# Typed messages made per node ahead of the sums, and the gathered far rows summed in four column groups

## The chip, the cores and the metric

One core of a Trainium2 chip runs the whole program in one launch. The metric is the device time in microseconds; three runs of the kernel before gave 1761.02, 1766.6 and 1767.4, median 1766.6.

## The reference

Two graph networks follow one another on 3125 nodes of 128 features and 100,000 edges sorted by destination. Each edge has a type, the argmax of four attributes.

```
x = layernorm(x + L0(x))              # 4 layers: sum over edges, three small products, two batch norms
x = layernorm(x + L1(x))
L1:  h = x
     for step in range(4):
         trans[t, n] = W_edge[t] @ h[n] + b_edge[t]        # four types
         a[d] = sum over edges e with dst d of trans[type_e, src_e]
         h = gru(a, h)                                     # W_ih, W_hh: 3 x 128 x 128 each
```

The change touches L1, the second network. Its message sum can be taken in either order: sum the h of the sources by type and multiply the four sums by the four matrices, or multiply every node by the four matrices first and sum the products.

## The kernel before, in words

**Build** (to about 270 us) turns the edge list into adjacency counts: for each unit of 64 destinations a matrix of sources (25 blocks of 128) by destinations in fp8, by type and, for the first network, over all types. The typed ones of the first 38 units go to HBM as `adjacency`; they are the *near* part, destinations 0 to 2431. Destinations 2432 to 3135 are the *far* part (22 *windows* of 32 destinations): for each the packed edges are gathered (`got_away`), at most 9 tiles of 128 edges a window. **First network** (to about 437 us): `packed_network`, its edge sum is the line L1030, products of 32 columns of weights in four column groups of the array. In its shadow VectorE makes the one-hots of the far edges (L1162): per window, tile and edge a row of 128 cells, 4 types x 32 destinations. **Middle normalise** (to 470 us): layer norm into `x_nm`, then `halves`: each value of h times 1024 as an f16 and the f16 of the rest (L1496 on ScalarE, L1468 on VectorE), stored as rows to `halves_rows` (L1351); the bias part of the sums, `a_bias`, is a product with the counts by type (L1420, copied at L1500); x is turned to `xt` (L1428, L1503).

**Second network**, `second_network`, four steps, written as a loop over pairs of steps. h lives twice: transposed in f32 in `xt`, and node by feature in `halves`, in two sets by parity of the step, so that a new one is written while the old one is read.

*Near.* Destinations are cut in chunks of 512 columns (0 to 3) and 384 (chunk 4). A tile is one chunk and one type: 25 blocks of sources x 2 halves = 50 products, L1770, accumulated in one of two banks `near_ps`. ScalarE copies each tile's sum (L1865) to `near`. After the four types `messages` multiplies by `W_edge` in f32 (L1715, each product is two records of TensorE) into `a_ps`, and VectorE adds the bias (L1954). SyncE loads the counts of a tile into `ring` (L1342), one slot by type, when the tile before in this slot is done.

*Far.* GpSimd gathers rows of `halves_rows` for window after window by indirect DMA, nine a window (L1693), into `fetched`, which has four slots (`FILL`); it begins a step when all seven pieces of rows are stored, and a slot is free when its window is summed. `away` on TensorE (L1751) sums a window: 9 tiles x 2 halves, the fetched rows (128 x 128, f16) as weights, the one-hots (128 cells, fp8) streamed, into a quarter of the bank `t_ps`. Four windows fill it, and ScalarE copies them together (L1874) to `far_near` by type; the far chunks 5 (384) and 6 (320) then take the same `messages`. `t_ps` is also used by the turns.

*Unit.* `gates` (L1725 to L1728): six f32 products a chunk. Sigmoids and tanh on ScalarE (L1883 to L1886), the mixing on VectorE (L1961 to L1982). `turn` transposes the new h on TensorE (L1738), ScalarE and VectorE write the halves (L1892, L1989), SyncE stores the rows (in its order between the loads).

*Order.* Each engine has its order written out by hand. On TensorE: after the first tile of chunk c the messages of chunk c-1, then a window, after the second tile the gates, then a window, after the third the turn, after the fourth two windows. In chunk 4 the far chunk 5 (`ASIDE`) comes along too, and windows 16 to 19 are summed behind the last tile. Windows 20 and 21, and the messages, gates and turns of chunk 4 (`BEHIND`) and of chunk 6, come in the first two tiles of the next step, whose products for blocks not known yet (`fresh`) stand last.

The end normalise runs from 1726 us to the end.

## Time and profile before

| | |
|---|---|
| median of three runs | 1766.6 us |
| profiled execution, its own time | 1758.42 us |
| its span, first to last instruction | 1756.8 us |
| TensorE products busy | 1515.8 us (86%) |
| VectorE, ScalarE, GpSimd busy | 470.8, 434.9, 832.6 us |
| 16 DMA engines | 234.67 MB, mean 134 GB/s |
| mean granted TensorE clock | 0.92 of full speed |

The page of the profile is one execution. Busy time is the union of an engine's instructions; TensorE's overlap each other, so for the cost of one in a stream the distance between starts is read, not its mean duration. In a timeline a row merges a run of one line's instructions, x50 is their count, and a bracket at the end is the idle time of the engine before the row, with what ended it. An f32 product shows as two records. The granted clock 1.00 is 2.4 GHz and 0.50 is 1.2 GHz.

### The profile page before, as it was taken

The numbers are of one execution on the slowest core, as the hardware profiler recorded it, in microseconds if no ns is written. First come the engines' busy times: TensorE is split into PE (matmuls) and PEld (weight loads), VectorE is DVE, ScalarE is ACT, GpSimd is POOL, SyncE is SP. The second block draws the span as 40 slices with busy tenths as digits, with TensorE's granted clock in tenths as the row PEclk, the third lists the DMA queues.
The fourth block names the chain that finished last, engine by engine and source line by source line (L and its number), as shares of the span: only waits on it lengthen the run. The fifth ranks groups of instructions, "written<-read, shape, count | busy, mean of one in ns | idle before, by whom it ended". The sixth has DMA issues, their size and how long they took to land. (4 is left out here: it accounts for less than half of the span.)

```text
span 1756.8 us, 27203 instructions
## 1 busy us (share of the span) xinstructions
PE 1515.8 (86%) x11113; PEld 866.2 (49%) x11113; DVE 470.8 (27%) x957; ACT 434.9 (25%) x606; POOL 832.6 (47%) x890
## 2 busy tenths in 40 slices
PE   3677768999899999958999995999999599999943
PEld 3465645555444545534445553444555344444632
DVE  7879994343501101100101120110112010011105
ACT  1778865555201101101001110110111010011101
POOL 3111070000266655624776563377757337765740
PEclk9878768999699999979999997999999799999976
DMA  5445540000565445515455452455545345554211
GB/s 131 172 180 223 211 157 16 2 2 4 200 198 165 157 148 161 174 21 190 128 182 181 129 168 71 146 165 173 193 132 159 80 144 165 171 165 132 78 32 38
DMA packets 142145, 234.67 MB, mean 134 GB/s; under 512 B 19542, under 2 KB 122967, under 8 KB 142020
## 3 DMA queue, kind: packets, MB, share of 16 engines
q1 hardware_dynamic: 113022, 177.12, 29.6%
q0 software_dynamic: 25856, 52.96, 11.1%
q10 hardware_dynamic: 3142, 2.80, 0.6%
q8 instruction: 94, 1.54, 0.4%
q14 instruction: 31, 0.25, 0.0%
HBM read 182.30 MB, written 40.48 MB: 127 GB/s over the span
## 5 line engine op out<-in xcount | busy, mean ns | idle before, releaser
L1693 POOL DMA_INDIRECT fetched<-halves_rows,away_rows x792 | 758.0, 957 | 671.5 <-issue 431.6
L1770 PE MATMUL near_ps<-ring,halves 128*128 128x512 fp8e4 (+1 forms) x4000 | 843.7, 371 | 6.3 <-issue 4.0
L1770 PEld LDWEIGHTS near_ps<-ring,halves 128*128 128x128 f16 x4000 | 390.8, 98 | 427.0 <-issue 19.8
L1865 ACT ACTIVATE near<-near_ps 128x512 f32<-128x512 f32 (+1 forms) x80 | 45.4, 576 | 673.1 <-PE near_ps L1770 447.1
L1954 DVE TENSOR_TENSOR a_sb<-a_ps,a_bias 128x512 f32<-128x512 f32 (+2 forms) x28 | 17.4, 623 | 646.8 <-PE a_ps L1715 646.7
L1751 PE MATMUL t_ps<-hot_words,fetched 128*128 128x128 fp8e4 x1584 | 107.8, 229 | 95.3 <-DMA fetched<-halves_rows,away_rows 95.3
L825 PE MATMUL win_ps<-where,which 128*128 128x125 fp8e4 (+1 forms) x1568 | 120.5, 235 | 64.2 <-ACT unit L568 40.4
L568 ACT ACTIVATE unit<-win_ps 128x1000 uint16<-128x1000 f32 (+1 forms) x196 | 153.2, 891 | 31.5 <-PE win_ps L825 20.5
L1751 PEld LDWEIGHTS t_ps<-hot_words,fetched 128*128 128x128 f16 x1584 | 101.2, 103 | 118.9 <-issue 114.1
L825 PEld LDWEIGHTS win_ps<-where,which 128*128 128x128 fp8e4 x1568 | 102.5, 112 | 83.2 <-ACT unit L568 42.3
L1961 DVE SCALAR_TENSOR_TENSOR u_sb<-hn_ps,b_hh,r_sb 128x512 f32<-128x512 f32 (+2 forms) x28 | 19.2, 684 | 339.5 <-ACT r_sb L1883 339.5
L1030 PE MATMUL h_ps<-adj,parts 128*32 128x384 fp8e4 (+1 forms) x2400 | 106.5, 332 | 0.0
L1030 PEld LDWEIGHTS h_ps<-adj,parts 128*32 128x32 bf16 x2400 | 68.6, 95 | 38.0 <-issue 1.8
L422 POOL CAST keys<-adj 128x256 bf16<-128x256 int32 (+1 forms) x21 | 9.9, 506 | 155.4 <-DVE adj L671 155.4
L723 DVE TENSOR_TENSOR which<-hot_words 128x1024 uint16<-128x1024 uint16 x98 | 74.1, 756 | 14.9 <-PE win_ps L825 14.8
L1115 ACT ACTIVATE excess<-adj,fifteen 128x2800 bf16<-128x2800 uint8 x28 | 73.6, 2628 | 0.8
L1715 PE MATMUL a_ps<-near,wet 128*128 128x512 f32 (+1 forms) x160 | 69.6, 578 | 0.0
L728 DVE TENSOR_TENSOR where<-hot_words,mask_key 128x1120 uint16<-128x1120 uint16 (+1 forms) x98 | 62.8, 641 | 0.0
L1725 PE MATMUL rz_ps<-xt,wht 128*128 128x512 f32 (+2 forms) x112 | 51.4, 540 | 1.6 <-DVE a_sb L1954 1.6
L1726 PE MATMUL rz_ps<-a_sb,wit 128*128 128x512 f32 (+2 forms) x112 | 51.2, 539 | 0.0
L1715 PEld LDWEIGHTS a_ps<-near,wet 128*128 128x128 f32 x160 | 31.1, 196 | 29.5 <-issue 24.4
L1989 DVE SCALAR_TENSOR_TENSOR halves<-t_ps,halves 128x512 f32 (+2 forms) x26 | 16.6, 638 | 102.8 <-ACT halves L1892 102.8
(261 smaller groups left out, 975.3 us busy)
## 6 DMA issues: line engine op xcount, KB each, us to landing
ring<-adjacency SPq DMA_DIRECT2D x64, 1600.0 KB, 7.4
adjacency<-unit SPq DMA_DIRECT2D x38, 800.0 KB, 3.4
ring<-adjacency SPq DMA_DIRECT2D x16, 1200.0 KB, 6.0
fetched<-halves_rows,away_rows POOLq DMA_INDIRECT x792
adj<-unit SPq DMA_DIRECT2D x49, 200.0 KB, 3.5
halves_rows<-halves SPq DMA_DIRECT2D x21, 256.0 KB, 5.6
halves_rows<-halves SPq DMA_DIRECT2D x9, 192.0 KB, 3.3
adj<-in_edge_attr SPq DMA_DIRECT2D x2, 686.0 KB
```

Source lines behind the costliest of these rows:

```text
L568: nc.scalar.activation(to, of, ACT.Copy, scale=1.0 / ONE_VALUE).then_inc(windows_out, 1)
L723: nc.vector.tensor_tensor(which[:, r, at, :].rearrange("p w (a b d) -> p w a b d", b=2, d=2), low.rearrange("p w (b d) -> p w b d", d=2).u ...
L728: nc.vector.tensor_tensor(where[:, r, at, k0:, :].rearrange("p w k (a b) -> p w k a b", b=2), block_hot[:, s, of, :].rearrange("p w (a b) ...
L825: last = nc.tensor.matmul(win_ps[:, at, cell:cell + cells], which[:, r, i, :].bitcast(F8), where8[:, r, i, T + 1 - cells // NB:T + 1, 0:NB ...
L1030: last = nc.tensor.matmul(h1_ps[j * H:(j + 1) * H, k, 0:n * UD], keep.parts[:, s, i, :], keep.adj[:, u0:u0 + n, block_at(i), :], start=Fal ...
L1115: nc.scalar.activation(excess[:, :], keep.adj_bytes[:, k * SLICE:(k + 1) * SLICE], ACT.Relu, bias=keep.fifteen[:, :], accum_out=keep.exces ...
L1693: nc.gpsimd.indirect_dma_start(fetched[:, w % FILL, t, :], None, scratch.halves[parity], bass.IndirectOffsetOnAxis(ap=row, axis=0)).then_i ...
L1715: last = nc.tensor.matmul(a_ps[:, 0:w], keep.wet[:, t, :], sums[:, t, :], start=(t == 0), stop=(t == T - 1))
L1725: nc.tensor.matmul(rz_ps[:, g, 0:w], keep.wht[:, g, :], h, start=True, stop=False)
L1726: nc.tensor.matmul(rz_ps[:, g, 0:w], keep.wit[:, g, :], a_sb[:, 0:w], start=False, stop=True)
L1751: last = nc.tensor.matmul(t_ps[:, q * P:(q + 1) * P], fetched[:, q, t, i * D:(i + 1) * D], keep.hot[:, f * FILL + q, t, :], start=(t == 0 ...
L1770: last = nc.tensor.matmul(near_ps[:, t % 2, 0:w], keep.halves[:, parity, b, i, :], ring8[:, t, 0:w // UD, b, :], start=(b == 0 and i == 0) ...
```

## The change

The order of product and sum is turned around. `make` multiplies a block of nodes by `W_edge` for the four types (block of `xt` as weights, `wet` streamed) into a bank; ScalarE and VectorE write the halves of these messages. There is one set of halves now, [node, type], 25 x 4 blocks. A group for `make` is one block with four types (512 columns) in step 0, and later four blocks with one type (four products of 128 columns) for blocks that are known by the last chunk, one block with four types for the five blocks that are updated last (16 to 18, 23, 24). Groups 0 to 14 are made in the tiles of chunk 4, after each three blocks (`DURING`), groups 15 to 24 in the join of two steps. This overwrites halves of which the last chunk has no more need.

A chunk's four tiles now accumulate into one bank of `near_ps`, 200 products, and VectorE takes the sum with scale and bias (`messages`) right from there; `near`, `a_ps`, L1865 and L1715 are gone, and so is `turn`. `W_edge` is scaled in the build by the largest row sum of its absolute values, so that the messages fit the halves; the scales come back in `near_scale` and `far_scale`.

The rows in HBM are now one for each node and type, 12,544 of 512 bytes a step, and the gather takes message rows. A far one-hot has 32 cells instead of 128 (`hot`, 128 edges x 32 destinations). In `windows` the one-hots are the weights and the fetched messages are streamed (128 columns); tile k goes to column group k mod 4, so the four groups of 32 partitions of `strip_ps` hold partial sums. ScalarE copies such a strip, and `gather_strips` turns it and adds the four groups by one product with `keep.stack` (four identities of 32 stacked), VectorE scales and adds the bias. Windows are placed after each tile by the table `WINDOWS_AFTER`; the last two come in the join.

In the join the four tiles of chunk 0 run first over the known blocks, all types, then over the five fresh ones. The far chunks are 512 and 192 columns wide now. All steps are written out without loops. In the normalise the halves and the row stores are gone.

```diff
+                if u == EDGE_INVERSE_AFTER:
+                    dve.wait_ge(edge_sums, 1)
+                    c.step(nc.vector.tensor_reduce(w_bound, w_sums, AX.X, ALU.max))
+                    c.step(nc.vector.tensor_scalar(w_bound, w_bound, 1e-30, None, ALU.max))
+                    nc.vector.reciprocal(w_inverse, w_bound).then_inc(edge_inverse, 1)
...
-            if out is None:
-                for q, b0, n in groups:
-                    dve.wait_ge(hi_ready, q + 1)
-                    nc.vector.scalar_tensor_tensor(out=keep.halves[:, 0, b0:b0 + n, 1, :], in0=keep.x_nm[:, b0:b0 + n, :], scalar=SPLIT,
-                                                   in1=keep.halves[:, 0, b0:b0 + n, 0, :], op0=ALU.mult, op1=ALU.subtract
-                                                   ).then_inc(lo_ready, 1)
...
+LATER = ([(b0, 4, 0, 1) for b0 in (0, 4, 8)]
+         + [(b0, 4, 1, 1) for b0 in (0, 4, 8)] + [(12, 4, 0, 1), (12, 4, 1, 1)]
+         + [(b0, 4, 2, 1) for b0 in (0, 4, 8, 12)] + [(ASIDE_AT, ASIDE_BLOCKS, t, 1) for t in range(3)]
+         + [(b0, 4, 3, 1) for b0 in (0, 4, 8, 12)] + [(ASIDE_AT, ASIDE_BLOCKS, 3, 1)]
+         + [(b, 1, 0, T) for b in FRESH])
+DURING = {0: (0, 0), 1: (0, 3), 2: (3, 8), 3: (8, 15)}
+HELD, NEWEST = 15, 20
+WINDOWS_AFTER = {(0, 3): (0,), (1, 0): (1,), (1, 1): (2,), (1, 2): (3, 4), (1, 3): (5,), (2, 0): (6,), (2, 1): (7,), (2, 2): (8,),
+                 (2, 3): (9,), (3, 0): (10,), (3, 1): (11,), (3, 2): (12,), (3, 3): (13,), (4, 0): (14, 15), (4, 1): (16,),
+                 (4, 2): (17, 18), (4, 3): (19,)}
+WINDOWS_LAST = (20, 21)
...
+            for i in range(NB):
+                store(0, i)
+            for s in range(STEPS):
+                for c in range(DENSE):
                     for t in range(T):
...
+                        load(s * DENSE + c + 1, t)
+                        if c == DENSE - 1 and s + 1 < STEPS:
+                            for i in range(*DURING[t]):
+                                store(s + 1, i)
+                if s + 1 < STEPS:
+                    for i in range(HELD, len(LATER)):
+                        store(s + 1, i)
...
+                pool.wait_ge(rows_out, groups_before(s + 1) * 16)
+                for w in range(NOW):
+                    n = s * NOW + w
+                    if n >= FILL:
+                        pool.wait_ge(strip_done, n - FILL + 1)
...
+            def make(s, i):
+                k = made_group(s, i)
+                b0, nb, t0, nt = group_of(s, i)
+                if k >= 2:
+                    pe.wait_ge(lo_done, k - 1)
+                if s:
+                    pe.wait_ge(h_done, max(units_before(s - 1, b0 + j) for j in range(nb)))
+                    if k % 2:
+                        pe.wait_ge(a_ready, s * DENSE - (1 if i < HELD else 0))
+                to = group_ps(s, i)
+                for j in range(nb):
+                    at = (b0 + j) * P
+                    last = nc.tensor.matmul(to[:, j * nt * D:(j + 1) * nt * D], keep.xt[:, at:at + block_rows(b0)],
+                                            keep.wet[:, t0:t0 + nt, :].rearrange("p t d -> p (t d)"), start=True, stop=True)
+                last.then_inc(y_done, 1)
...
+                for b in blocks:
+                    for i in range(2):
+                        last = nc.tensor.matmul(near_ps[:, g % 2, 0:w], halves[:, b, t, i, :], ring8[:, t, 0:w // UD, b, :],
+                                                start=((t, b) == first and i == 0), stop=((t, b) == final and i == 1))
...
+            def windows(s, ws):
+                if ws:
+                    n = s * NOW + ws[0]
+                    pe.wait_ge(far_left, n)
+                for slot, w in enumerate(ws):
+                    n, at = s * NOW + w, slot * D
+                    pe.wait_ge(fetched_in[n % FILL], (n // FILL + 1) * 16 * NT)
+                    for k0 in range(0, NT, GROUPS):
+                        for i in range(2):
+                            for k in range(k0, min(k0 + GROUPS, NT)):
+                                j = k - k0
+                                last = nc.tensor.matmul(strip_ps[j * OW:(j + 1) * OW, at:at + D], keep.hot[:, w, k, :],
+                                                        fetched[:, n % FILL, k, i * D:(i + 1) * D],
+                                                        start=(k0 == 0 and i == 0), stop=(k + GROUPS >= NT and i == 1))
+                    last.then_inc(strip_done, 1)
+            def gather_strips(s, ws):
+                if ws:
+                    pe.wait_ge(strip_left, s * NOW + ws[-1] + 1)
+                for slot, w in enumerate(ws):
+                    last = nc.tensor.matmul(far_cols(slot, 1), strips[:, slot, :], keep.stack[:, :], start=True, stop=True)
+                if ws:
+                    last.then_inc(far_done, len(ws))
+            def dense(s, c, t, makes=()):
+                at = 4
+                tile(s, c, t, list(range(at)))
+                gather_strips(s, windows_before(c, t))
+                for i in makes:
+                    make(s + 1, i)
+                    tile(s, c, t, list(range(at, at + 3)))
+                    at += 3
+                if at < NB:
+                    tile(s, c, t, list(range(at, NB)))
+                windows(s, WINDOWS_AFTER.get((c, t), ()))
+            def join(s):
+                gather_strips(s - 1, WINDOWS_AFTER[(DENSE - 1, T - 1)])
+                make(s, 15)
+                gates(s - 1, BEHIND)
+                make(s, 16)
+                windows(s - 1, WINDOWS_LAST)
+                tile(s, 0, 0, list(range(0, 4)))
+                make(s, 17)
+                gather_strips(s - 1, WINDOWS_LAST)
+                tile(s, 0, 0, list(range(4, 8)))
+                make(s, 18)
+                gates(s - 1, NCH - 1)
+                make(s, 19)
+                tile(s, 0, 0, list(range(8, 12)))
+                for i in range(NEWEST, NEWEST + 2):
+                    make(s, i)
+                tile(s, 0, 0, list(range(12, 16)))
+                for i in range(NEWEST + 2, len(LATER) - 1):
+                    make(s, i)
+                tile(s, 0, 0, KNOWN[16:])
+                make(s, len(LATER) - 1)
+                for t in range(1, T):
+                    tile(s, 0, t, KNOWN)
                 for t in range(T):
...
+                    tile(s, 0, t, FRESH)
+                    windows(s, WINDOWS_AFTER.get((0, t), ()))
...
+                nc.vector.scalar_tensor_tensor(out=a_sb[:, 0:w], in0=near_ps[:, g % 2, 0:w], scalar=keep.near_scale[:, 0:1],
+                                               in1=keep.a_bias[:, cols(c)], op0=ALU.mult, op1=ALU.add).then_inc(a_ready, 1)
```

## Rows read from the trace of the kernel before

**Rows 1.** Page, part 2: tenths busy and tenths of TensorE's full clock, 40 slices.
```profile
PE   3677768999899999958999995999999599999943
...
PEclk9878768999699999979999997999999799999976
```

**Rows 2.** Busy time by stretch: the four steps of the second network.
```profile
471.00:768.00 297.00, 273.82 (x1511) 142.78 (x1512) 25.46 (x40) 34.86 (x52) 189.47 (x198) 0.95 0.50 154
768.00:1085.00 317.00, 289.01 (x1567) 153.18 (x1565) 33.50 (x56) 30.48 (x54) 188.96 (x198) 0.95 0.47 145
1085.00:1393.00 308.00, 285.38 (x1560) 150.66 (x1558) 33.50 (x56) 41.96 (x63) 189.44 (x198) 0.97 0.48 149
1393.00:1706.00 313.00, 288.57 (x1567) 153.06 (x1566) 33.60 (x56) 30.49 (x54) 189.59 (x198) 0.95 0.41 125
```

**Rows 3.** Groups by line: count, busy us, mean ns, then idle before and releasers.
```profile
L1770 PE MATMUL near_ps<-ring,halves 128*128 128x512 fp8e4 (+1 forms) x4000 | 843.7, 371 | 6.3 <-issue 4.0 <-ACT near L1865 2.1
...
L1693 POOL DMA_INDIRECT fetched<-halves_rows,away_rows x792 | 758.0, 957 | 671.5 <-issue 431.6 <-DMA halves_rows<-halves 126.5 <-PE t_ps L1751 113.4
...
L1751 PE MATMUL t_ps<-hot_words,fetched 128*128 128x128 fp8e4 x1584 | 107.8, 229 | 95.3 <-DMA fetched<-halves_rows,away_rows 95.3
...
L1715 PE MATMUL a_ps<-near,wet 128*128 128x512 f32 (+1 forms) x160 | 69.6, 578 | 0.0
...
L1989 DVE SCALAR_TENSOR_TENSOR halves<-t_ps,halves 128x512 f32 (+2 forms) x26 | 16.6, 638 | 102.8 <-ACT halves L1892 102.8
...
L1892 ACT ACTIVATE halves<-t_ps 128x512 f32 (+2 forms) x26 | 14.5, 556 | 32.4 <-PE t_ps L1738 32.4
```

**Rows 4.** Timeline of TensorE, end of step 0: start, us, engine, line.
```profile
738.90 4.18 PE L1751 MATMUL t_ps<-hot_words,fetched 128*128 128x128 fp8e4 x72
753.85 2.08 PE L1751 MATMUL t_ps<-hot_words,fetched 128*128 128x128 fp8e4 x18 [10.76 <-DMA fetched<-halves_rows,away_rows]
```

**Rows 5.** Timeline of all engines, start of step 1.
```profile
801.47 0.56 DVE L1989 SCALAR_TENSOR_TENSOR halves<-t_ps,halves 128x384 f16<-128x384 f32 x1 [3.85 <-ACT halves L1892]
...
807.10 0.94 POOL L1693 DMA_INDIRECT fetched<-halves_rows,away_rows  x1 [44.09 <-DMA halves_rows<-halves]
...
808.35 0.94 POOL L1693 DMA_INDIRECT fetched<-halves_rows,away_rows  x1 [0.31 <-issue]
```

**Rows 6.** Timeline of TensorE, chunks 3 and 4 of step 3.
```profile
1613.72 10.95 PE L1770 MATMUL near_ps<-ring,halves 128*128 128x512 fp8e4 x50
...
1624.51 2.17 PE L1751 MATMUL t_ps<-hot_words,fetched 128*128 128x128 fp8e4 x36
...
1626.52 8.29 PE L1770 MATMUL near_ps<-ring,halves 128*128 128x384 fp8e4 x50
...
1634.65 3.60 PE L1715 MATMUL a_ps<-near,wet 128*128 128x512 f32 x8
...
1647.21 1.02 PE L1725 MATMUL rz_ps<-xt,wht 128*128 128x512 f32 x2
...
1652.36 2.74 PE L1715 MATMUL a_ps<-deg_row,wet 128*128 128x384 f32 x8
```

**Rows 7.** Timeline of TensorE, build.
```profile
103.98 1.92 PE L853 MATMUL misc_ps<-w1t,xt 128*128 128x32 f32 x16
```

**Rows 8.** Timeline of TensorE, first network.
```profile
314.11 1.90 PE L1085 MATMUL y_ps<-w,xt 32*128 32x32 f32 x50
...
317.53 26.56 PE L1030 MATMUL h_ps<-adj,parts 128*32 128x384 fp8e4 x600
...
344.02 1.02 PE L995 MATMUL h_ps<-cols,ident 128*128 128x448 f32 x2
```

**Rows 9.** Page, part 6: DMA issues, size, us from issue to landing.
```profile
ring<-adjacency SPq DMA_DIRECT2D x64, 1600.0 KB, 7.4
```

**Rows 10.** Timeline: middle normalise and the last gates.
```profile
461.92 5.46 PE L1428 MATMUL middle_n_ps<-ident,x_nm 128*128 128x128 f32 x25
...
1720.45 0.70 PE L1728 MATMUL in_ps<-a_sb,wit 128*128 128x320 f32 x2
```

745 lines of the change are left out of this document (324 added, 421 removed).

## The prediction

> **What bounds the kernel now.** I read the page first. Its slices show TensorE full from the fourteenth slice on, with a dent at the end of each quarter of the second network and a dent in the granted clock beside it [rows 1]. The first network and the build end before 471 us and are nearly untouched by the change, so I cut the rest into the four steps [rows 2]: 297, 317, 308 and 313 us, of which TensorE is busy 273.8, 289.0, 285.4 and 288.6. It is therefore TensorE's own stream that fills a step, plus 23 to 28 us of idling, 98 us in all.
>
> Where that idling sits is in the timeline of TensorE at the end of a step [rows 4]. Windows 16 to 19 are summed together only after the last tile; not before that are the four slots of `fetched` free, so window 20 waits 10.8 us for its gather, and window 21 waits as long again (this pair is there in all four steps, eight waits; three shorter ones inside steps bring the sum to 95 us, as the row of the window sums in the groups by line has it [rows 3]: 95.3). The second pass of those two windows also runs at the lower clock: 2.08 us for a window [rows 4] against 1.0 [rows 6].
>
> GpSimd is the second thing to watch. One indirect DMA follows another by 1.25 us [rows 5], so a window of nine takes 11.25 us and the 22 windows of a step 247.5. It may start only when all rows of the step are stored: 5.0 us after the last `halves` left VectorE (start 802.1, first gather 807.1) [rows 5]. Any step is at least this stretch plus whatever lies before the last row is stored.
>
> **What a step of TensorE is made of (at full clock).** All from [rows 6], start to start: a tile of 512 columns 10.79 us, one of 384 columns 8.13, four typed messages of 512 columns 3.43 (eight records of 0.43; other widths in proportion), a window 1.0, the six gate products of 512 columns 5.15. Per step: tiles 16 x 10.79 + 4 x 8.13 = 205.1; messages of 7 chunks 21.0; gates 31.6; windows 22.1; turns 25 x 0.11 = 2.7. Sum 282.5. With 24 us idle and some 3 to 5 for work at the lower clock that is 310 to 312, which is what steps 1 to 3 take on average (313). The model holds to 3 us.
>
> **The change, part by part.**
>
> *Tiles and gates.* The 4000 products of L1770 stay as they are, 205.1 us a step; only which half table and bank they use changes. The gates have other widths for the last two chunks (512 and 192 instead of 384 and 320): the same 31.6.
>
> *Messages become "makes".* The 21.0 us of L1715 and the 2.7 of the turns go. In their place every node block is multiplied by the four matrices. In steps 1 to 3 this is 80 products of 128 columns and 5 of 512. The latter cost 4 x 0.2145 = 0.86 each, 4.3 together. For a 128-column f32 product I have no row; each is two records with an own weight load. Bound below: 128 of 512 columns, 0.215. Bound above: the pace of a record whose load of 128x128 f32 isn't hidden, L853, 16 records in 1.92, 0.12 each [rows 7], to which no more than the 0.107 of streaming is added: 0.45. The loads and the products of this engine overlap in every row here, so I take the pace of L853: 0.24, 19.2 together. Makes: 23.5 a step (21.5 to 40). So messages move rather than shrink: no gain.
>
> *Windows.* 18 products of 128 columns stay 18 products of 128 columns, but with 32 columns of weights in four column groups. The row for such products is L1030: 600 in 26.5 us, 0.044 each although each streams 384 or 448 columns (0.16 to 0.19 alone), so four run beside each other [rows 8]. With 128 columns the streaming share would be only 0.013. The smallest products seen, L1085 with 32 columns, still take 0.038 [rows 8]. Bounds: 0.24 us a window (all four beside, nothing else) to 1.0 (as now) or somewhat above it. I take 0.038 x 18 = 0.7: 15.4 a step instead of 22.1.
>
> The Trainium skill, "TensorEngine Tiling (Array Packing)", Key Properties, says that changing the tiling mode drains the TensorE. That speaks against the change, as every window goes from full array to column groups and back. The trace disagrees where it does just that: L1030 ends at 344.09 by its row and the next full-array product starts at 344.02 [rows 8]. The same page, Instruction Overhead, gives a floor of some 60 cycles for a product; at 2.4 GHz that would be an estimate of 0.45 us a window, and the sum would be 6 us a step lower.
>
> *Stack products.* New: each window's strip is turned and its four groups added by one f32 product with 32 moving columns. That is exactly L853's form: 2 x 0.12 = 0.24 [rows 7], 22 of them 5.3 us a step. They wait for a copy by ScalarE, but they stand one tile later in the queue, so nothing queued behind them waits, except at the very end.
>
> *Sum for a full step.* 205.1 + 31.6 + 23.5 + 15.4 + 5.3 = 280.9. TensorE's stream shrinks by 1.6 us only. **The gain is the idling**, if it goes.
>
> *Does it go?* Windows are now summed after each tile of the last chunk (14 and 15, 16, 17 and 18, 19), as they no longer share a bank with the turns. Window 20's slot is free after the second tile, 21's after the third. The last chunk lasts 4 x 8.13 + 10.3 (gates) + 15 (makes) + 6 = 63 us. Then GpSimd is no longer held by slots but by its pace. Count from the start J of the part that joins two steps. The makes of the newest blocks end there behind gates 3.9 and 1.9, ten makes 9.1, windows 1.4 and four or five pieces of a tile 8.6: J + 26, their evacuation + 2, the store + 5 [rows 5]: the gather starts at J + 33 and has the last window at J + 33 + 247.5 + 2 = J + 282.5. TensorE wants windows 20 and 21 some 7 us into the next join, at J + 281 + stalls + 7 = J + 290. So the waits vanish with 6 to 8 us to spare, and what is late next is GpSimd. Without the idling the clock has no reason to fall either, and the 3 to 5 us go with it.
>
> *New small waits.* In the join the tiles of chunk 0 end nearly together (only then are the newest blocks added), and each of the next loads takes 7.4 us to land [rows 9] while 7 us of work are left: 1 us. Makes pass ScalarE (0.56) and VectorE (0.64) [rows 3] through two banks: a make of 1.0 and the piece of a tile behind it of 1.0 cover that chain of about 1.3 a bank pair; but behind the gates, VectorE's in-order queue (about 5.5 us of mixing and updating) stands ahead of the next halves: 0.5 to 1 us each, three times. The hand-over from the last tile to its sum: 0.5. Together 3.6: a full step takes 284.5.
>
> *Step 0.* Its 25 makes of 512 columns stand ahead of the first tile with nothing beside them. Bounds: TensorE's own 25 x 0.86 = 22, and all three engines in turn, 25 x (0.86 + 0.6 + 0.7) = 54. Two banks overlap two of them: 2.15 + 0.5 for hand-overs per two makes, 33; with a clock that is low at first I take 35. Step 0: 35 + 205.1 + gates 25.7 + windows 14 + stack 4.8 + makes for the next step 15 x 4 x 0.24 = 14.4 + waits 3 = 302, against 297: 5 us lost.
>
> *Last step and end.* No makes for a next step, so TensorE reaches the last windows at about J + 277, and here GpSimd decides: J + 282.5, then window (at low clock 1.4), copy, stack product, sum, and six gates of 192 columns at low clock, 3.9: last gates end at J + 290. Now they end at 1721.15 [rows 10], 328 after 1393: 38 us gained. Behind them the unit is 192 instead of 320 wide: 1 us.
>
> *Ahead.* The middle normalise loses its seven halves on either engine, whose copies stand between the bias copies; the turns of x start at 461.92 behind them [rows 10]. They could start when the last x is normalised, some 4 us earlier: 4 gained. Storing four times the rows costs 4.8 MB more a step on queues busy for half the time [rows 2], hidden unless the last one lands late. The work added to the build (four sums on ScalarE while it idles, five tiny operations on VectorE, one on GpSimd): 1 us lost, 0 to 3. The one-hots that become smaller lie under TensorE's first network: nothing.
>
> **Sum.** 4 - 1 - 5 + (317 - 284.5) + (308 - 284.5) + 38 + 1 = 93. The profiled execution took 1758.4 us (span 1756.8), so its like afterwards takes 1665. The median of the runs, 1766.6, lies 8 us above that execution; I carry the 8 along and forecast **1673**. Less than 0.5% (9 us) can't be told from no change.
>
> **Rivals.**
>
> *A, forecast: TensorE's stream sets the step, idling gone.* 1673, own range 1660 to 1692 (makes and first-step fill at their other ends). Chance 0.58.
>
> *B, the gather sets the step.* If windows cost 0.24 to 0.45 and makes 0.22, TensorE falls below GpSimd's J + 275.5 from join to join; steps 1 and 2 then take 275.5 and no less: 18 us less, 1655. If instead the stores (512-byte rows, four times as many) land 15 us late, each of the three full steps is 8 to 10 us longer: 1700. For it: only 6 to 8 us of slack, and in step 1 now, where the gather started at 807 [rows 5], a window waited for it inside the step. Against: stores now land 5 us after their halves. Chance 0.15.
>
> *C, column groups don't pay.* Each product as dear as now or dearer by unhidden loads or drains, 0.056 to 0.1 each, 1.0 to 1.8 us a window: 0.3 to 1.1 x 88 windows = 26 to 97 us more, 1699 to 1770, most of the chance near the low end, to 1727. For it: the row of L1030 hides loads behind 384 columns, here there are 128. Against: L1085. Chance 0.2.
>
> *D, slower.* The clock. If TensorE, broken up by makes, stacks and waits for two other engines, is granted 1.2 GHz through the last chunk and the join, the 63 + 61 us of each of three such stretches double: up to 370 us more. It decides from the point where a quarter of them (93 of 372 us) runs at the lower level; all of them would give 2043, a third 1797. For it: the slices show the clock lowered (7, 6) where TensorE works in short pieces with waits, as at the end of the run [rows 1]. Against: the last chunk now, with gates, messages and turns between its pieces, runs at the full-clock paces of [rows 6] and has no such waits. Chance 0.05.
>
> **Numbers.** A, B and C are all faster than before by over 0.5%: 0.93. Slower is D, 0.05; 0.02 is left for a sum of mishaps that ends at no change. The range takes A, B and the greater part of C: 1648 to 1722.
>
> **What would show it.** Right: no waits of 10 us for `fetched` at step ends; idling in steps 1 and 2 below 6 us each and the clock at 1.00; joins 284 us apart; windows of 0.7; makes of four products 1.0 us; first tile about 35 us after the first make; last step ended by a wait for `fetched` of 4 to 8 us. Wrong: windows of 1 us or more (C), step distances of 276 with waits for `fetched` or gathers that start later than J + 38 (B), a clock below 0.9 in the joins (D), makes at 0.45 a product (+ 17 us a step, to 1723).

## The result, and the profile after

The changed kernel takes 1644.9 us (median of four, 1643.0 to 1646.8) against 1764.1 (1761.0 to 1767.4) for the kernel before in the same session: ratio 0.932, interval 0.930 to 0.935. It gained 119 us. Forecast were 1673 and a range from 1648 to 1722: the kernel is faster and the idling at the ends of the steps went as said, but the time lies 28 us below the forecast and 3 us below the range. The profiled executions are 1756.8 and 1643.1 us in span, 113.7 apart.

Busy time by stretch of the four steps after, cut where each join begins (columns as in [rows 2]):

```profile
472.50:765.00 292.50, 287.95 (x1628) 140.88 (x1628) 51.52 (x86) 39.64 (x72) 189.32 (x199) 0.99 0.56 175
765.00:1042.60 277.60, 275.27 (x1696) 144.72 (x1694) 46.70 (x85) 32.58 (x64) 188.12 (x198) 1.00 0.58 183
1042.60:1320.60 278.00, 275.30 (x1695) 144.69 (x1694) 46.70 (x84) 32.58 (x64) 188.88 (x199) 1.00 0.59 183
1320.60:1601.00 280.40, 266.10 (x1606) 133.50 (x1606) 40.42 (x75) 25.79 (x53) 188.49 (x199) 0.98 0.52 157
```

Against [rows 2] the idling of TensorE in a step fell from 23 to 28 us to 2 to 5, in the first three, and the granted clock rose from between 0.95 and 0.97 to between 0.98 and 1.00. Only the last stretch still idles, 14 us. The groups by line say what for:

```profile
L1765 PE MATMUL near_ps<-ring,halves 128*128 128x512 fp8e4 (+1 forms) x4000 | 850.0, 369 | 2.3 <-DMA ring<-adjacency 2.3
...
L1801 PE MATMUL strip_ps<-fetched,hot_words 128*32 128x128 f16 x1584 | 42.6, 222 | 13.7 <-DMA fetched<-message_rows,away_rows 13.7
...
L1811 PE MATMUL strip_ps<-stack,strips 128*128 128x32 f32 x176 | 26.4, 248 | 2.1 <-ACT strips L1911 2.1
```

L1765 is the old L1770 and costs about what it did (850.0 us busy against 843.7); L1801 answers to L1751: 42.6 us for the same 1584 products that took 107.8, and 13.7 us of waiting for rows instead of 95.3 [rows 3]. On GpSimd the waits by releaser (us in total, times, longest) changed as much; before, "PE t_ps" stood at 113.4:

```profile
POOL fetched L1727 <- issue: 238.3, 782, 0.3
POOL fetched L1727 <- DMA message_rows<-halves: 128.7, 4, 36.6
POOL fetched L1727 <- PE strip_ps L1801: 4.0, 6, 1.0
```

So slots hold GpSimd for 4 us instead of 113. The timeline of TensorE in a middle chunk, and at the very end:

```profile
956.92 0.51 PE L1801 MATMUL strip_ps<-fetched,hot_words 128*32 128x128 f16 x18
957.36 1.90 PE L1765 MATMUL near_ps<-ring,halves 128*128 128x512 fp8e4 x8
959.10 0.30 PE L1811 MATMUL strip_ps<-stack,strips 128*128 128x32 f32 x2
959.24 9.23 PE L1765 MATMUL near_ps<-ring,halves 128*128 128x512 fp8e4 x42
...
1601.78 0.82 PE L1801 MATMUL strip_ps<-fetched,hot_words 128*32 128x128 f16 x18 [12.65 <-DMA fetched<-message_rows,away_rows]
```

Start to start, a window is 0.44 us (956.92 to 957.36), the stack product 0.14 (959.10 to 959.24), and the last window of the run waits 12.65 us for its rows. The wait for the first gather of each step is on GpSimd's own timeline:

```profile
509.06 1.08 POOL L1727 DMA_INDIRECT fetched<-message_rows,away_rows  x1 [36.55 <-DMA message_rows<-halves]
...
794.45 0.94 POOL L1727 DMA_INDIRECT fetched<-message_rows,away_rows  x1 [33.85 <-DMA message_rows<-halves]
...
1072.02 0.94 POOL L1727 DMA_INDIRECT fetched<-message_rows,away_rows  x1 [29.08 <-DMA message_rows<-halves]
```

The join of step 1 begins at 765.0, so the gather starts at J + 29.4 (forecast 33).

### The profile page after: what moved, and what is told of

The parts are those of the page before. It is cut to its first block and busy times, and to the rows that moved or that the text cites. A ratio compares the mean times of both kernels' runs of the same rounds, so it can differ in the third digit from the quotient of the medians.

```text
span 1643.1 us, 26664 instructions
## 1 busy us (share of the span) xinstructions
PE 1480.4 (90%) x11531; PEld 829.0 (50%) x11531; DVE 499.8 (30%) x1046; ACT 423.4 (26%) x634; POOL 831.0 (51%) x892
## 5 line engine op out<-in xcount | busy, mean ns | idle before, releaser
L1727 POOL DMA_INDIRECT fetched<-message_rows,away_rows x792 | 754.8, 953 | 371.0 <-issue 238.3
L1765 PE MATMUL near_ps<-ring,halves 128*128 128x512 fp8e4 (+1 forms) x4000 | 850.0, 369 | 2.3 <-DMA ring<-adjacency 2.3
L1765 PEld LDWEIGHTS near_ps<-ring,halves 128*128 128x128 f16 x4000 | 388.2, 99 | 419.4 <-issue 18.1
L1911 ACT ACTIVATE strips<-strip_ps 128x128 f32<-128x128 f32 x72 | 21.6, 300 | 750.4 <-PE strip_ps L1801 654.3
L1981 DVE SCALAR_TENSOR_TENSOR a_far<-strip_ps,far_scale,a_bias 128x32 f32<-128x32 f32 x72 | 18.4, 256 | 293.5 <-PE strip_ps L1811 288.0
L1971 DVE SCALAR_TENSOR_TENSOR a_sb<-near_ps,near_scale,a_bias 128x512 f32<-128x512 f32 (+1 forms) x20 | 14.5, 723 | 253.9 <-PE near_ps L1765 253.9
L734 DVE TENSOR_TENSOR which<-low_hot,eight_hot 128x1024 uint16<-128x1024 uint16 x98 | 67.5, 688 | 12.4 <-PE win_ps L842 12.0
L739 DVE TENSOR_TENSOR where<-hot_words,mask_key 128x1120 uint16<-128x1120 uint16 (+1 forms) x98 | 69.7, 712 | 0.0
L1745 PE MATMUL rows_ps<-wet,xt 128*128 128x128 f32 (+2 forms) x280 | 55.2, 331 | 5.5 <-POOL halves L1718 2.8
L1745 PE MATMUL near_ps<-wet,xt 128*128 128x128 f32 (+1 forms) x280 | 54.7, 330 | 4.2 <-DVE halves L1962 4.2
L1801 PE MATMUL strip_ps<-fetched,hot_words 128*32 128x128 f16 x1584 | 42.6, 222 | 13.7 <-DMA fetched<-message_rows,away_rows 13.7
L1801 PEld LDWEIGHTS strip_ps<-fetched,hot_words 128*32 128x32 fp8e4 x1584 | 29.6, 96 | 42.1 <-issue 28.7
```

The source lines that it names most:

```text
L734: nc.vector.tensor_tensor(which[:, r, at, :].rearrange("p w (a b d) -> p w a b d", b=2, d=2), low.rearrange("p w (b d) -> p w b d", d=2).u ...
L739: nc.vector.tensor_tensor(where[:, r, at, k0:, :].rearrange("p w k (a b) -> p w k a b", b=2), block_hot[:, s, of, :].rearrange("p w (a b) ...
L1727: nc.gpsimd.indirect_dma_start(fetched[:, n % FILL, k, :], None, scratch.rows[s % 2][0:NPAD * T, :], bass.IndirectOffsetOnAxis(ap=row, axi ...
L1745: last = nc.tensor.matmul(to[:, j * nt * D:(j + 1) * nt * D], keep.xt[:, at:at + block_rows(b0)], keep.wet[:, t0:t0 + nt, :].rearrange("p ...
L1765: last = nc.tensor.matmul(near_ps[:, g % 2, 0:w], halves[:, b, t, i, :], ring8[:, t, 0:w // UD, b, :], start=((t, b) == first and i == 0), ...
L1801: last = nc.tensor.matmul(strip_ps[j * OW:(j + 1) * OW, at:at + D], keep.hot[:, w, k, :], fetched[:, n % FILL, k, i * D:(i + 1) * D], star ...
```

## The experiments

The open questions were where the idling had come from, whether its end is most of the gain, and why a window is so cheap. The table has, in us, the median, the waits of TensorE for gathered rows, and the time in which GpSimd was held by slots.

| kernel | time | TensorE for rows | GpSimd by slots |
|---|---|---|---|
| before | 1764.1 | 95.3 | 113.4 |
| before, own slots for windows 20, 21 | 1732.0 | 66.1 | 82.1 |
| before, six slots | 1683.2 | 16.1 | 15.5 |
| before, own slots, 5 of 9 gathers | 1663.1 | 0 | 448.3 |
| changed | 1644.9 | 13.7 | 4.0 |
| changed, 5 of 9 gathers | 1630.8 | 0 | 420.5 |
| changed, two slots | 1747.7 | 96.5 | 121.3 |
| changed, one column group | 1710.9 | 2.1 | 54.9 |
| changed, half windows of 64 columns (one run) | 1645.3 | 19.7 | 3.5 |
| the same, 5 of 9 gathers | 1624.8 | 0 | 414.6 |
| changed, first makes inside a tile | 1636.4 | 20.2 | 0 |
| the same, 5 of 9 gathers | 1623.7 | 0 | 410.9 |
| first makes inside a tile, all gathers, newest makes sooner | 1635.8 | 16.0 | 0 |

**1. The kernel before with own slots for windows 20 and 21.**

```diff
-                        if w >= FILL:
+                        at = w % FILL if w < NOW // FILL * FILL else w - NOW // FILL * FILL + FILL
+                        if FILL <= w < NOW // FILL * FILL:
                             pool.wait_ge(fetched_done, s * NOW + (w - FILL + 1))
```

> The kernel before with one thing of the change alone: windows 20 and 21 get slots of their own (six slots of `fetched` instead of four; room is made by using the first network's W3 table as `h_new`), so their gathers need not wait for windows 16 to 19, which still come behind the last tile. Messages, turns and full-array windows stay. Theory (the idling at the step ends is most of the gain): the eight waits of 10.8 us and the low clock behind them go. Then GpSimd's pace sets the step: the gather starts 38.7 us after the first tile, 247.5 us for 22 windows and 2 to land, so about 288 us from step to step instead of 313, step 0 about 273 instead of 297, and the last step ends about 22 us earlier: some 85 to 95 us faster, 1670 to 1680. Rival (the gain lies in TensorE's own work, cheaper windows and no messages, and waits would only move elsewhere): less than 40 us faster, 1725 or more.

Measured: 1732.0 us (1731.0 to 1741.3), ratio 0.984 (0.980 to 0.987), 33 us gained. The waits of TensorE by releaser, and two rows of its timeline at the end of step 0:

```profile
PE t_ps L1762 <- DMA deg_row<-halves_rows,away_rows: 41.1, 4, 11.2
PE t_ps L1762 <- DMA fetched<-halves_rows,away_rows: 25.0, 7, 6.1
...
752.97 2.08 PE L1762 MATMUL t_ps<-hot_words,fetched 128*128 128x128 fp8e4 x18 [4.25 <-DMA fetched<-halves_rows,away_rows]
765.42 1.65 PE L1762 MATMUL t_ps<-hot_words,fetched_last 128*128 128x128 fp8e4 x14 [10.37 <-DMA deg_row<-halves_rows,away_rows]
```

Window 20 now waits 4 us, window 21 still 10, though no slot keeps either. The theory that these two slots are the cause falls. The reason lies inside the step. The timeline of GpSimd, before (one of three such rows in step 0, a chunk apart) and in this experiment:

```profile
576.12 0.94 POOL L1693 DMA_INDIRECT fetched<-halves_rows,away_rows  x1 [10.73 <-PE t_ps L1751]
```

```profile
694.16 0.94 POOL L1703 DMA_INDIRECT fetched<-halves_rows,away_rows  x1 [10.77 <-PE t_ps L1762]
...
802.55 0.94 POOL L1703 DMA_INDIRECT fetched<-halves_rows,away_rows  x1 [40.64 <-DMA halves_rows<-halves]
```

TensorE takes four windows a chunk, 56 us; GpSimd needs 45 for them, and waits the other 11 with four slots full. From 694.16 it still has six windows before it, 6 x 11.25 = 67.5, and is through at 762, whatever slots the last two have.

**2. The same lead with six slots in rotation.**

```diff
-                        if w >= FILL:
-                            pool.wait_ge(fetched_done, s * NOW + (w - FILL + 1))
+                        at = w % 6
+                        if w >= 6:
+                            pool.wait_ge(fetched_done, s * NOW + (w - 6 + 1))
```

> The kernel before with six slots for gathered rows in rotation (window modulo 6) instead of four. Own slots for windows 20 and 21 alone brought 33 us and left waits of 41.1 and 25.0 us for gathered rows; the trace of that run has GpSimd held 10.8 us in each chunk by slots (82.1 us in 19 waits). Theory: GpSimd spends its lead on the four-slot rotation inside the step, so the last windows come late whatever slots they have; with six slots it runs at its own pace (247.5 us a step), is through with window 21 before TensorE asks for it, and the 66 us go, and a few more where the clock falls behind them: 1661 to 1670. That would be 70 to 75 of the change's 119 us won by order alone. Rival: the lead doesn't matter, or the start of the gather (34 us into a step) makes GpSimd's 247.5 us the bound, and most of the wait returns: 1700 or more.

Measured: 1683.2 us (1681.1 to 1686.0), ratio 0.954 (0.951 to 0.957). It is neither value: 82 us won against the 1764.7 that the kernel before took beside it, 13 us short of the theory's 1661 to 1670. Most of the rest stands in these rows:

```profile
815.12 2.08 PE L1763 MATMUL t_ps<-hot_words,fetched 128*128 128x128 fp8e4 x18 [6.08 <-DMA fetched<-halves_rows,away_rows]
1048.43 3.65 PE L1763 MATMUL t_ps<-hot_words,fetched 128*128 128x128 fp8e4 x36 [7.10 <-issue]
...
1342.03 2.08 PE L1763 MATMUL t_ps<-hot_words,fetched 128*128 128x128 fp8e4 x18 [5.50 <-DMA fetched<-halves_rows,away_rows]
```

GpSimd is at its own pace now, held for 15.5 us in all, and at two places the old order asks for rows that aren't there: for window 1 behind chunk 0 (815.12), while the gather began only at 788, and for the last ones at the end of a step (1342.03). For the 7.10 us before 1048.43 the trace names no releaser. The last gather of that step was issued at 1036.89 and a load of `ring` at 1037.40, and from 1040 to 1044 the DMA engines were busy for 0.96 of the time; so the rows were probably landing late, which no run tests. The slots inside the step were the main cause. The rest, 20 us above the floor of the next experiment, goes with where the windows are placed and with these landings; no run moves the windows of the old order alone.

**3. Floors: 5 of 9 gathers, in the old order and in the new.** TensorE has the same products; four of the nine tiles of a window take rows gathered for other tiles, so the far sums are not the reference's. The old order keeps the own slots of experiment 1.

```diff
-                        for t in range(NT):
+                        for t in range(5):
```

> The kernel before with own slots for windows 20 and 21, gathering 5 of the 9 tiles of a window (the four others take the rows of the first ones again, so the far sums are not the reference's); TensorE has the same products. GpSimd needs 137 us a step instead of 247.5, so no wait for it can be left. This is the floor of TensorE's old order. Theory: 1655 to 1665, some 10 to 20 us above the changed kernel, the difference being windows of 1.0 us against 0.44 (4 x 22 x 0.56 = 49 us), less the stack products (4 x 22 x 0.16 = 14) and the makes ahead of step 0 (32.5 us, of which some 15 come back in the other steps). Rival: the changed kernel's stream is shorter by much more than its rows say and the old order stands at 1690 or above without any waiting.

> The changed kernel, but GpSimd gathers five of the nine tiles of each window, and TensorE sums nine with four of them taken twice, so the far sums are not the reference's; TensorE's work is the same. GpSimd needs 6.25 us a window instead of 11.25. Theory (TensorE's stream sets steps 0 to 2, GpSimd only the end): distances of steps stay at 277 to 278 us, only the waits of 1.0 and 12.7 us in front of the last two windows and the low clock behind them go: 14 to 17 us faster than the changed kernel, 1628 to 1631. Rival (gathers, by pace or by traffic, also hold the steps): step distances shrink by 3 us or more each, below 1622.

Measured: old order 1663.1 us (1658.9 to 1665.9), new order 1630.8 (1630.1 to 1631.6). Both theories hold. The two floors split the 119 us: taking all waiting for rows from the old order gives 1764.7 - 1663.1 = 101.6 (idling and the low clock behind it); the new order's floor is 32.3 lower; and the changed kernel pays 14.1 above its floor. That 101.6 + 32.3 - 14.1 = 119.8 is 1764.7 - 1644.9 again follows from the way it is split and tests nothing, and the terms come from measurements beside which the kernel before differed by up to 3 us. What tests it are the parts: the 14.1 agree with the 13.7 of waits in the changed kernel, and the 32.3 with the pieces: windows 88 x (1.0 - 0.44) = 49 less; stacks 88 x 0.16 = 14 more; makes 32.5 + 3 x 22.2 = 99 in place of messages and turns, 4 x 23.7 = 95; together 31.

**4. Two slots in the changed kernel.**

```diff
-FILL = 4
+FILL = 2
```

> The changed kernel with two slots of `fetched` instead of four. Theory (a window's gather starts when the window two places before is summed, and takes 11.25 us and 1.9 to land; otherwise nothing changes): from the order of tiles and windows I get step distances of about 295 instead of 278 us and 76 us more in all, 1720 (range 1705 to 1735), with the waits at the pairs (4; 15; 17, 18; 20, 21). Rival (slots matter only at the step ends): 20 to 30 us more, 1670.

Measured: 1747.7 us (1745.5 to 1750.0), 103 us more than the changed kernel took beside it (1644.3), 28 above the 1720 expected and above its range.

```profile
PE strip_ps L1801 <- DMA fetched<-message_rows,away_rows: 96.5, 18, 12.1
```

83 us of the 103 are waits for rows; the mean granted clock of the profiled execution is 0.909, where it was 0.931, which my sum had left out. The new order needs the four slots; with two it ends 14 us below the kernel before, which took 1762.1 beside it.

**5. One column group.** All tiles of a window go to the first group, and the stack product becomes a turn of 32 rows (two more edits, left out here).

```diff
-                                last = nc.tensor.matmul(strip_ps[j * OW:(j + 1) * OW, at:at + D], keep.hot[:, w, k, :],
+                                last = nc.tensor.matmul(strip_ps[0:OW, at:at + D], keep.hot[:, w, k, :],
...
```

> The changed kernel, but all nine tiles of a window go to column group 0, one behind the other in the same 32 partitions; the strip is turned by a product with a 32x32 identity. Same number of products, same columns. Theory (groups run beside each other): a product of 128 columns then costs its 0.053 us of streaming, a window 1.0 us instead of 0.44, 12 us more in each of steps 0 to 2, little more in the last, which waits for the gather anyway: 1680 to 1688. Rival (0.0244 us is what any such product with a load of 32 columns costs, whichever group): no change, 1645. Rival 2 (the load is not hidden when the group is the same): above 1.0 us a window, over 1690.

Measured: 1710.9 us (1707.9 to 1713.3), ratio 0.969 (0.967 to 0.972): beyond the theory, in the range of the second rival.

```profile
989.56 1.18 PE L1801 MATMUL strip_ps<-fetched,hot_words 128*32 128x128 f16 x18
990.67 1.90 PE L1765 MATMUL near_ps<-ring,halves 128*128 128x512 fp8e4 x8
992.50 0.40 PE L1811 MATMUL strip_ps<-ident,strips 32*128 32x32 f32 x2
992.84 2.33 PE L1765 MATMUL near_ps<-ring,halves 128*128 128x512 fp8e4 x10
```

A window is 1.11 us instead of 0.44, and the turn 0.34 instead of 0.14. 0.67 + 0.20 are 0.87 a window, 77 in all; the waits for rows fall from 13.7 to 2.1, which leaves 65 of the 66 measured. The theory had set 1.0 against 0.44, which is 10 us too little, and left out the dearer turn, 18 us. So the number is the second rival's, but its reason (loads that aren't hidden) is not what the rows show. Where two windows follow one another, they tell what of the 1.11 us belongs to the products. In this kernel:

```profile
890.73 2.18 PE L1801 MATMUL strip_ps<-fetched,hot_words 128*32 128x128 f16 x36
892.84 1.90 PE L1765 MATMUL near_ps<-ring,halves 128*128 128x512 fp8e4 x8
```

In the changed kernel, and one window alone in the kernel before (two are in [rows 6]):

```profile
865.54 0.84 PE L1801 MATMUL strip_ps<-fetched,hot_words 128*32 128x128 f16 x36
866.31 1.90 PE L1765 MATMUL near_ps<-ring,halves 128*128 128x512 fp8e4 x8
```

```profile
1584.54 1.17 PE L1751 MATMUL t_ps<-hot_words,fetched 128*128 128x128 fp8e4 x18
1585.55 10.95 PE L1770 MATMUL near_ps<-ring,halves 128*128 128x512 fp8e4 x50
```

| start to start, us | one window | two | the second |
|---|---|---|---|
| full array (before) | 1.01 | 2.01 | 1.00 |
| one column group | 1.11 | 2.11 | 1.00 |
| four column groups (changed) | 0.44 | 0.77 | 0.33 |

In one group the second window costs just what it costs on the full array, 0.056 us a product. In four groups it costs a third: nine tiles go round four groups, so the first group gets tiles 0, 4 and 8, six of the 18 products, and 6 x 0.056 = 0.33. The groups run wholly beside each other, and the fullest one sets the time. Either way about 0.11 us is paid once for each visit to the column groups, however many windows it has; the full array pays nothing like it. What it consists of no run isolates. So it is the four groups side by side that make a window cheap, not 32 columns of weights. The Trainium skill, "TensorEngine Tiling (Array Packing)", Restrictions, says that column tiling turns the fast weight load off; no cost of that shows here, as the second window takes 1.00 us in one group and on the full array.

**6. Columns or a fixed cost.** In the second-half products only 64 columns are streamed.

```diff
-                                last = nc.tensor.matmul(strip_ps[j * OW:(j + 1) * OW, at:at + D], keep.hot[:, w, k, :],
-                                                        fetched[:, n % FILL, k, i * D:(i + 1) * D],
+                                last = nc.tensor.matmul(strip_ps[j * OW:(j + 1) * OW, at:at + D // (i + 1)], keep.hot[:, w, k, :],
+                                                        fetched[:, n % FILL, k, i * D:i * D + D // (i + 1)],
```

> The changed kernel, but the second-half products of each window (9 of 18) stream 64 columns instead of 128, so the low half of the far messages is added for half of the features only. Theory A (a window's products are bound by a fixed cost of each, about 0.024 us, with four groups beside each other): window stays at 0.44 us for 18 and the total at 1645. Theory B (streaming shared by two at a time): 9 of 18 products take half, window 0.33 us, 2.4 us less a step, about 1637.

Measured: 1645.3 us, just what the fixed cost foretold. The trace says otherwise:

```profile
956.04 0.43 PE L1801 MATMUL strip_ps<-fetched,hot_words 128*32 128x128 f16 x18
956.40 1.90 PE L1765 MATMUL near_ps<-ring,halves 128*128 128x512 fp8e4 x8
...
1328.34 0.43 PE L1801 MATMUL strip_ps<-fetched,hot_words 128*32 128x128 f16 x18 [3.03 <-DMA fetched<-message_rows,away_rows]
```

A window is 0.36 us, not 0.44, and TensorE, sooner at the join, waits there for its rows. It isn't GpSimd's pace that is late. From the timelines of SyncE and GpSimd in this kernel:

```profile
1318.11 0.36 SPq L1366 DMA_DIRECT2D ring<-adjacency  x1
...
1318.76 0.94 POOL L1727 DMA_INDIRECT fetched<-message_rows,away_rows  x1 [0.30 <-issue]
```

The last gather of the step is issued at 1318.76, and its window starts 9.6 us later. In the last step of the changed kernel that distance is 4.4 (1597.41 to 1601.78). At the join SyncE issues a load of 1600 KB and ten stores at the same moment, and the DMA engines are busy all the time (share 1.04 from 1324.0 to 1328.3, against 0.50 from 1598 to 1602 in the last step of the changed kernel). That this traffic delays the landing is likely and not tested.

The total agreed with the fixed cost for the wrong reason, so the same was run with 5 of 9 gathers:

> The changed kernel with 5 of 9 gathers and 64 instead of 128 streamed columns in the second-half products of a window (parts of the far sums are missing). The trace with the narrower products alone shows a window in 0.36 us instead of 0.44, yet the time did not move (1645.25), and waits for gathered rows grew from 13.7 to 19.7 us. Theory: a window's time does follow its columns, and there the gather took the saving. With the gather out of the way (5 of 9 gathers alone gave 1630.8) it appears: 88 x 0.08 = 7 us, 1623 to 1625. Rival, a fixed cost per product: 1630 to 1632.

Measured: 1624.8 us (1623.7 to 1627.6), 6 below the floor of 1630.8: the cost follows the columns. The first column group streams 3 x 128 + 3 x 64 = 576 columns where it streamed 768; at 2.4 GHz that is 0.24 us instead of 0.32, and 0.08 is what a window saved. Two windows in a row (865.30 to 865.92) take 0.62 us here, 0.26 more than one, and again 0.1 a visit is left over.

**7. The makes of step 0 inside the first tile.** From the fourth make on, each is followed by one block (two products) of the tile.

```diff
             for i in range(NB):
                 make(0, i)
+                if i >= LAG:
+                    tile(0, 0, 0, [i - LAG])
+            tile(0, 0, 0, list(range(NB - LAG, NB)))
```

> The changed kernel, but in step 0 each make of 512 columns from the fourth on is followed by one block of the tile of type 0 (two products, 0.43 us), and the rest of this tile follows the 25 makes. Theory (the makes of step 0 leave TensorE idle 0.4 us each, as the pair PE, ScalarE, VectorE through two banks sets 1.27 us a make): 22 blocks fit into the gaps, the makes still end at the same time, the gather starts at the same time, and the first chunk ends 9 to 10 us earlier; GpSimd has the last windows of step 0 some 3 us before they are wanted. 9 to 10 us faster than the changed kernel, 1635. Rival 1 (the extra work delays the makes, since TensorE comes late to a free bank): makes end some us later, gain 3 to 6, 1640. Rival 2 (GpSimd takes over in step 0): a wait for `fetched` at the first join and no gain.

> The changed kernel itself, as the measure for the other kernels of this call: 1645 us, 0.9324 of the kernel before.

Measured side by side: 1636.4 us (1634.9 to 1645.0, ratio 0.929, 0.928 to 0.931) against 1644.3 for the changed kernel again (1643.1 to 1647.2, ratio 0.934, 0.932 to 0.935). The profiled execution is the slowest of the five and shows why not all of it need arrive: the first join begins 7.0 us sooner (stack product at 758.41 against 765.44), but the make of the last block there only 1.8 sooner (787.67 against 789.46), as now this window is late:

```profile
768.39 0.51 PE L1802 MATMUL strip_ps<-fetched,hot_words 128*32 128x128 f16 x18 [3.40 <-DMA fetched<-message_rows,away_rows]
```

> The changed kernel with 5 of 9 gathers and the 25 makes of step 0 interleaved with pieces of the first tile. Interleaving alone gave 1636.4 (8 us less) in the timed runs, while its profiled execution (1644.9) shows only 2 us less in step 0 and a wait of 3.4 us for gathered rows at its end. Theory: TensorE saves about 8 us (25 idle stretches of 0.22 us and the hand-overs), and the gather takes part of it when it binds: with the gather out of the way 1630.8 - 8 = 1622 to 1624 in profile and timed runs alike. Rival, interleaving saves 2 us and the 8 of the timed runs are spread: 1628 to 1629.

Measured: 1623.7 us (1623.2 to 1624.7), 7.1 below the floor: the saving of TensorE is real, and late rows take part of it with all gathers. The last gather of step 0 was issued at 758.18, so here too the window waited for the landing, 10.2 us, and not for GpSimd. Why the four other executions of the full version lie 6 to 10 us below the profiled one stays open.

**8. The same, and the newest blocks made sooner in the join.** The five newest makes stand behind 8, 10 and 12 blocks of the tile instead of 12, 16 and all 20 known ones; the last strips and the gates of the last chunk move up too, and so does the order of ScalarE and VectorE (left out here).

```diff
-                tile(s, 0, 0, list(range(8, 12)))
-                for i in range(NEWEST, NEWEST + 2):
-                    make(s, i)
-                tile(s, 0, 0, list(range(12, 16)))
+                make(s, NEWEST)
+                tile(s, 0, 0, list(range(8, 10)))
+                make(s, NEWEST + 1)
+                make(s, NEWEST + 2)
+                tile(s, 0, 0, list(range(10, 12)))
...
+                tile(s, 0, 0, KNOWN[12:])
```

> The same with the join reordered too: the sum of the last two strips, the gates of the last chunk and the five makes of the newest blocks come before most of the tile pieces. Theory (the last step waits for a gather that starts 29.4 us after its join begins): rows are stored about 3 us earlier in each step, the first gather comes at J + 26.5 instead of J + 29.4, which shortens the end alone: 3 us below the kernel of e6, 1632. Rival (the makes then wait for ScalarE and VectorE and TensorE idles more in each join): each of three steps 1 to 3 us longer, 1636 to 1644.

Measured: 1635.8 us (1633.5 to 1642.5), not to be told from 1636.4. The gathers do start sooner, as the theory said: that of step 2 begins 25.6 us after the first stack product of its join (1043.23 to 1068.83), 29.0 in the changed kernel (1042.99 to 1072.02). The profiled executions differ by 2.5 us (1642.5 against 1645.0), near the 3 that this should bring; the medians do not, so it stays open whether it gains anything. Both kernels are better than the changed one, by 8 us.

## Why the prediction was right and wrong

*What bounds the kernel, and that the gain is the idling.* Right: 101.6 us of the 119 are waiting for rows and the low clock behind it (98 idle and 3 to 5 a step had been read). But why the windows were late was read from the end of the step alone [rows 4], where the row of L1693 already had 113.4 us of GpSimd held by TensorE [rows 3]. Experiments 1 and 2 correct it: the lead is lost once a chunk in full slots, long before windows 20 and 21.

*Windows* is the step that failed: this term of the sum was too large. It stood at 0.7 us a window, from L1085's 0.038 a product [rows 8], and measured 0.44 alone and 0.33 more for a second one, inside its bounds of 0.24 and 1.0. L1085 has 32 rows of weights and f32 operands; I took the row nearest in size, where the row of the same form, L1030 at four groups, had already said that columns cost a quarter. In step 1 the windows add up to 9.4 us instead of 15.4. The estimate from the Trainium skill, "TensorEngine Tiling (Array Packing)", Instruction Overhead, some 60 cycles a product or 0.45 us a window, was nearer by its number. But with 64 columns in half the products the mean distance is 0.020 us, below those 0.025, and so a fixed floor isn't what sets it here (experiment 6); it came near by luck. The prediction also took the change between the full array and column groups as free, since L1030 ends at 344.09 and the next product starts at 344.02 [rows 8]. The ends of products in a profile are modelled, so these two numbers can't show that; the lone windows show about 0.11 us a visit (experiment 5).

*Stack products.* 0.24 from L853 [rows 7]; measured 0.14 in a middle chunk and 0.36 for two: 1.8 us a step.

*Makes.* Those of 128 columns measured 0.9 a make of four (0.224 a product; forecast 0.24), those of 512 as forecast.

```profile
736.43 1.14 PE L1745 MATMUL rows_ps<-wet,xt 128*128 128x128 f32 x8
737.41 1.14 PE L1765 MATMUL near_ps<-ring,halves 128*128 128x384 fp8e4 x6
738.38 1.05 PE L1745 MATMUL near_ps<-wet,xt 128*128 128x128 f32 x8
739.27 1.14 PE L1765 MATMUL near_ps<-ring,halves 128*128 128x384 fp8e4 x6
741.14 1.16 PE L1745 MATMUL rows_ps<-wet,xt 128*128 128x128 f32 x8 [0.73 <-DVE halves L1962]
```

The last row is the forecast wait for VectorE's queue behind the gates, 0.5 to 1; it is 0.73. The first tile of step 0 starts 32.5 us after the first make (472.57 to 505.04) instead of 35.

*The steps.* Step 0: 292.4 to 302 forecast (297 before, so 4.6 gained instead of 5 lost); the 9.6 are windows 5.2, makes 2.5, stacks 1.6. Steps 1 and 2: 277.6 and 278.0 to 284.5. Added up start to start from TensorE's timeline, step 1 is tiles 207.4 (forecast 205.1), gates 32.1 (31.6), makes 22.9 (23.5), windows 9.4 (15.4), stack products 3.5 (5.3) and idling 2.3 (3.6). Windows are by far the largest miss, and the tiles went the other way: they cost 2.3 us more than 20 whole ones at the pace of [rows 6]. Last gates end at J + 288.3 (forecast J + 290), set by the gather as said: 39.7 gained to 38. Two sizes were off there and nearly cancel: the gather began at J + 29.5 instead of J + 33, and the last rows landed 4.4 us behind the issue of their gather, where the sum had 1.25 + 2.

*Ahead.* The middle normalise gave 2.8 us for 4; build and first network cost 3.7 for 1.

*The 8 us carried along* had no ground. The profiled execution of the kernel before, 1758.4, is at the low edge of what this kernel gives (1758 to 1769 in one session of seven), and that of the kernel after, 1644.9, is at its median. Of the 28 us missed, 20 are terms of the sum and 8 this one.

*The rivals.* B's condition came true (windows 0.44, makes 0.224) but not its price: the steps stayed at 277.6 and 278.0, which is TensorE's own stream, as the floor of 5 of 9 gathers has the same two at 277.0 and 277.3. With the narrower windows, where rows are late at two joins, they took 277.3 and 279.2, counted behind the last window of each join: the two limits lie within some 2 us of each other, and experiments 6 and 7 crossed over. The gather is that near because its last rows land 8 to 10 us behind their issue at a join. C and D did not come: the clock is 1.00 in steps 1 and 2. The range ended 7 us below B's 1655. Windows and stack products at their measured 0.44 and 0.16 and no 8 us carried would have put the sum itself at 1673 - 17 - 5 - 8 = 1643; that it would have come within 2 us is partly luck, as the tiles and the build cost more than forecast and the makes and small waits less.

## What to carry to other kernels

Where a producer runs ahead in a ring of slots, read how long it was held over the whole step, not only the wait at its end: lead lost to full slots early comes back as idling late. A step with two limits close together (here within some 2 us) hides what an experiment saves on one; take the other limit away before concluding from a total. Column groups are worth it when four go side by side: the fullest group sets the time, so the tiles should be dealt evenly, and each visit has its price, so windows are cheaper in a row. To tell the price of a visit from that of a product, compare one window with two. And how long a gather's rows take to land is read at the place where they are wanted, with the traffic of that place.

## What the runs showed of the hardware

- Products of 128 streamed columns with own weights, 18 of them behind 18 others: 0.056 us each on the full array and in one column group, 0.33 us for all 18 in four groups, of which the fullest has six.
- A visit to the column groups between full-array products: about 0.11 us on top, once, whether one window or two and whether one group or four.
- 64 columns instead of 128 in half of them: 0.36 us a window instead of 0.44, 0.020 a product on average.
- The full-array products right behind a window run at their usual pace: 957.36 to 959.10, eight products of 512 columns in 1.74 us, 0.217 each against 0.216 in a whole tile [rows 6].
- A turn of a 32-row operand by an f32 product took 0.34 us, one of 128 rows with the same 32 moving columns 0.14.
- The indirect gather of 128 rows of 512 bytes kept its pace of 1.25 us whether the table had 3136 or 12,544 rows and whether the stores were four times as many.
- The rows of the last gather of a step were there 4.4 us behind its issue where the DMA engines were half busy (0.50), and 9.6 us behind it at a join where they were busy all the time (1.04). That the traffic is the reason was not tested.
